# Building a routing list on VectorE: one tensor-scalar operation per row instead of broadcast tensor-tensor operations

### Which function is being tuned?

```python
x = x + _L0_attn_ref(_layernorm(x), ...)          # x: 2 x 2048 x 256
h = _layernorm(x)
logits = jnp.einsum('btd,ed->bte', h, router_w)
expert_ids = jnp.argmax(jax.nn.softmax(logits, axis=-1), axis=-1)
mask = jax.nn.one_hot(expert_ids, 8, dtype=x.dtype)
h = jnp.square(jax.nn.relu(jnp.einsum('btd,edh->ebth', h, expert_fc)))   # hidden width 1024
out_e = jnp.einsum('ebth,edh->ebtd', h, expert_proj)
x = x + jnp.einsum('ebtd,bte->btd', out_e, mask)
```

### Which lines change?

The slot part of a row becomes one tensor-scalar operation with two scalars per partition (compare with `hi_f`, multiply by `token_r`), and the row part one with one scalar (compare with `lo_f`). The buffer `slot_v` and its semaphore are gone. The five steps are 4, 8, 8, 8 and 4 rows long (before: 4, 4, 8, 8, 8). VectorE makes the row parts of rows 0 to 19, ScalarE those of rows 20 to 31, GpSimd none. The counts of fillers ahead of the steps stay 0, 2, 6, 0, 0.

```diff
--- before.py
+++ after.py
@@ -116,7 +116,6 @@
         xe = gate_cols[:, 14 * TT:16 * TT].rearrange("p (h d) -> p h d", h=2)
 
         far_v = gate_cols[:, 16 * TT:16 * TT + 12 * P].rearrange("p (r c) -> p r c", c=P)
-        slot_v = gate_cols[:, 0:NR * NSLOT].rearrange("p (r s) -> p r s", r=NR)
 
 
         mixer = ExitStack()
@@ -233,9 +232,7 @@
         s_cnt = sem("s_cnt")
         s_tot = sem("s_tot")
         s_pos = sem("s_pos")
-        s_hotv = sem("s_hotv")
         s_hot = sem("s_hot")
-        s_hotp = sem("s_hotp")
         s_hota = sem("s_hota")
         s_hots = sem("s_hots")
         s_slot = sem("s_slot")
@@ -262,8 +259,8 @@
 
         s_tick = sem("s_tick")
 
-        HOT = [slice(0, 4), slice(4, 8), slice(8, 16), slice(16, 24), slice(24, 32)]
-        HOT_V, HOT_S, HOT_G = 3, slice(16, 28), slice(28, 32)
+        HOT = [slice(0, 4), slice(4, 12), slice(12, 20), slice(20, 28), slice(28, 32)]
+        HOT_V, HOT_S = 3, slice(20, 32)
 
         block = ctx.enter_context(nc.Block(no_gpsimd_drain=True))
         QI = L // 4
@@ -422,12 +419,6 @@
 
             for dst, src in ((place_r, place_s), (tri_r, tri), (ones_r, ones)):
                 pool.tensor_scalar(dst[:], src[:], 1.0, 0.0, ALU.mult, ALU.add).then_inc(s_const, 1)
-
-
-            pool.wait_ge(s_pos, 1)
-            for r in range(HOT_G.start, HOT_G.stop):
-                last = pool.tensor_scalar(lo_hot[:, r, :], lane[:], lo_f[:, r:r + 1], None, ALU.is_equal)
-            last.then_inc(s_hotp, 1)
 
 
             pool.wait_ge(s_ids, 1)
@@ -986,8 +977,6 @@
                         pe.wait_ge(s_hot, n + 1)
                 if HOT_S.start <= r < HOT_S.stop and (r - HOT_S.start) % 4 == 0:
                     pe.wait_ge(s_hots, (r - HOT_S.start) // 4 + 1)
-                if r == HOT_G.start:
-                    pe.wait_ge(s_hotp, 1)
                 last = pe.matmul(bank[2][:, 0:NSLOT], lo_hot[:, r, :], slot_r[:, r, :],
                                  start=(r == 0), stop=(r == NR - 1))
             last.then_inc(s_slot, 1)
@@ -1265,17 +1254,13 @@
             dve.tensor_copy(lo_f[:], lo_i[:])
             dve.tensor_copy(hi_f[:], hi_i[:]).then_inc(s_pos, 1)
             dve.wait_ge(s_pos, 1)
-            for n, r in enumerate(HOT):
-                shape = [P, r.stop - r.start, NSLOT]
-                dve.tensor_tensor(slot_v[:, r, :], lane[:, 0:NSLOT].unsqueeze(1).to_broadcast(shape),
-                                  hi_f[:, r].unsqueeze(2).to_broadcast(shape), ALU.is_equal).then_inc(s_hotv, 1)
-                if n < HOT_V:
-                    rows_shape = [P, r.stop - r.start, P]
-                    dve.tensor_tensor(lo_hot[:, r, :], lane[:].unsqueeze(1).to_broadcast(rows_shape),
-                                      lo_f[:, r].unsqueeze(2).to_broadcast(rows_shape), ALU.is_equal)
-                dve.wait_ge(s_hotv, n + 1)
-                dve.tensor_tensor(slot_r[:, r, :], slot_v[:, r, :], token_r[:, r].unsqueeze(2).to_broadcast(shape),
-                                  ALU.mult).then_inc(s_hot, 1)
+            for n, step in enumerate(HOT):
+                for r in range(step.start, step.stop):
+                    if n < HOT_V:
+                        dve.tensor_scalar(lo_hot[:, r, :], lane[:], lo_f[:, r:r + 1], None, ALU.is_equal)
+                    last = dve.tensor_scalar(slot_r[:, r, :], lane[:, 0:NSLOT], hi_f[:, r:r + 1],
+                                             token_r[:, r:r + 1], ALU.is_equal, ALU.mult)
+                last.then_inc(s_hot, 1)
             dve.wait_ge(s_slot, 1)
             dve.tensor_scalar(ids[:], bank[2][:, 0:NSLOT], float(NTOK), None, ALU.add).then_inc(s_ids, 1)
```

### What does the profiler show before the change?

One profiled execution on the slowest core, in us unless ns is written; L12 is line 12 of the kernel. 1 busy time (PEld: TensorE's weight loads), 2 busy tenths in 40 slices (PEclk: granted clock), 3 DMA queues, 4 the chain that ended last, 5 costly groups with the idle time before them and its releaser, 6 DMA issues.

```text
span 410.2 us, 8881 instructions
## 1 busy us (share of the span) xinstructions
PE 389.4 (95%) x2909; PEld 356.3 (87%) x2909; DVE 265.9 (65%) x552; ACT 221.9 (54%) x441; POOL 230.3 (56%) x240
## 2 busy tenths in 40 slices
PE   3898999999998899999999999999999999999994
PEld 2677888757777658999999999999999999999994
DVE  4979674427778882565666765665676566567662
ACT  2555777324343251857645957645755764575542
POOL 5076586324335153396873587863684676368444
PEclk9999999989999998999999999999999999999998
DMA  7940000000211731135261044251152135100221
GB/s 236 358 175 1 2 2 1 2 0 2 107 79 46 261 139 28 27 129 170 42 238 50 21 140 157 82 202 52 35 199 98 29 89 196 52 21 26 60 53 40
DMA packets 13766, 37.38 MB, mean 91 GB/s; under 512 B 2604, under 2 KB 8111, under 8 KB 11696
## 3 DMA queue, kind: packets, MB, share of 16 engines
q1 hardware_dynamic: 9312, 26.81, 18.3%
q0 software_dynamic: 4064, 10.20, 8.9%
q10 hardware_dynamic: 368, 0.08, 0.1%
HBM read 28.53 MB, written 9.60 MB: 93 GB/s over the span
## 4 chain that ended last, share of the span: by engine, by line
PE 86%; DVE 7%; issue 2%; ACT 2%; POOL 1%; DMA 1%; DVEq 0%; ACTq 0%; POOLq 0%
PE bank L760 24%; PE bank L761 23%; PE bank L762 23%; PE bank L765 10%; PE bank L1000 2%; PE bank L807 2%; DVE xn L1077 1%; PE bank L910 1%; DMA ab_t_s<-ab_t_dram 1%; DVE hu L1092 1%; PE bank L991 1%; POOL xt_l L414 1%; DVE wh L1274 1%; PE bank L849 1%; PE bank L840 1%
## 5 line engine op out<-in xcount | busy, mean ns | idle before, releaser
L760 PE MATMUL bank<-wh,hid_l 128*128 128x256 f32 x320 | 92.3, 288 | 0.0
L760 PE MATMUL bank<-xe_h,wl 128*128 128x256 f32 x320 | 90.8, 284 | 0.0
L761 PE MATMUL bank<-xe_l,wh 128*128 128x256 f32 x320 | 90.7, 284 | 0.0
L762 PE MATMUL bank<-xe_h,wh 128*128 128x256 f32 x320 | 90.7, 284 | 0.0
L762 PE MATMUL bank<-wh,hid_h 128*128 128x256 f32 x320 | 90.7, 283 | 0.0
L761 PE MATMUL bank<-wl,hid_h 128*128 128x256 f32 x320 | 90.6, 283 | 0.0
L707 ACT ACTIVATE gate<-bank 128x512 f32<-128x512 f32 x80 | 47.6, 595 | 69.7 <-PE bank L762 69.7
L1300 DVE SCALAR_TENSOR_TENSOR bank<-bank,gate 128x512 f32<-128x512 f32 x80 | 55.9, 699 | 34.5 <-ACT gate L707 34.2
L380 POOL TENSOR_TENSOR wl<-wraw,wh 128x1024 fp32r<-128x1024 f32 x28 | 67.0, 2420 | 1.5 <-ACT wh L699 1.3
L760 PEld LDWEIGHTS bank<-xe_h,wl 128*128 128x128 f32 x320 | 61.5, 192 | 0.4 <-DVE xe_l L1293 0.4
L762 PEld LDWEIGHTS bank<-xe_h,wh 128*128 128x128 f32 x320 | 61.5, 192 | 0.0
(11 more groups left out here) (182 smaller groups left out, 729.3 us busy)
## 6 DMA issues: line engine op xcount, KB each, us to landing
wraw<-fc_dram SPq DMA_DIRECT2D x8, 1024.0 KB, 4.8
wraw<-proj_dram SPq DMA_DIRECT2D x8, 1024.0 KB, 5.0
x_rows<-rows SPq DMA_DIRECT2D x4, 1064.0 KB, 4.1
rows<-x_in_dram SPq DMA_DIRECT2D x6, 512.0 KB, 8.7
rows<-x_in_dram SPq DMA_DIRECT2D x4, 256.0 KB, 4.0
fetched<-x_rows,id_in POOLq DMA_INDIRECT x42, 2.9
out_dram<-gate,id_out POOLq DMA_INDIRECT x40
place_s<-place_dram SPq DMA_DIRECT2D x1, 264.0 KB, 4.9
```

What stands on the lines that cost most here:

```text
L760: pe.matmul(dst, lhs[1], rhs[0], start=start, stop=False)
L761: pe.matmul(dst, lhs[0], rhs[1], start=False, stop=False)
L762: return pe.matmul(dst, lhs[0], rhs[0], start=False, stop=stop)
```

### How fast was the old version?

| what | before |
| --- | --- |
| time, median of 3 (lowest to highest) | 410.18 us (410.11 to 410.36) |
| the profiled execution's own time, its span | 411.93 us, 410.2 us |
| PE, DVE, ACT, POOL busy, share of the span | 95%, 65%, 54%, 56% |
| granted TensorE clock, mean over the span | 0.987 |
| engines in the chain that ended last | PE 86%, DVE 7%, issue 2%, ACT 2%, POOL 1%, DMA 1% |
| transposes of the first tile (L1000) in that chain | from 163.34 us |
| one operation of L1287 in the stretch 156 to 166 us (two scalars, 128 x 256 f32) | 414 ns |
| GpSimd's four row parts (L429) | 148.56 us, 5.59 us |
| ScalarE's last group of row parts (L678) | ends 154.10 us |

### Faster or slower?

New time over old: 1.0142, so slower.

The changed kernel takes 416.09 us (median of 4 runs, 415.80 to 416.37) against 410.27 us before: a ratio of 1.0142, 95% interval 1.0123 to 1.0161. That is 5.8 us slower, where 411.0 us was forecast with a range up to 413.0.

The account below looks back on a forecast made before the run. VectorE's stream was taken as the bound: the list ends about 0.75 us later, fillers give back about 0.35 us or nothing, making +0.4 to +0.9 us; predicted 411.0 us, 80% range 410.2 to 413.0.

Parts of the forecast that it names:

- VectorE's sum for the list: VectorE's operations making the list parts: 32 slot operations at 0.112 us and 20 row operations at 0.193, 7.45 us against 6.98 before.
- Row 19, the last of the third step: Row 19 ready at 154.6 us on VectorE, then 20 list matmuls take 2.7 us, to 157.35; list ends 0.75 us later.
- The slot parts of the last 12 rows hide: VectorE's slot parts of the last 12 rows, ready at 155.95 us, hide behind TensorE's last 20 list matmuls.
- The clock: TensorE waits about 1.3 us before row 4, so its clock may fall earlier and stay low longer, for up to 3 us.
- The 22 fillers behind the list: TensorE's fillers, ending at 163.34 us, are binding; give back about 0.35 us if the clock rises as before, otherwise nothing.
- The case for 409.6 us: One-scalar fp32 compare at twice the rate: row 19 ready 1.3 us earlier, at 153.3; faster by over 0.2% given 0.08.
- GpSimd's four rows bounded nothing: The four rows removed from GpSimd in the list were said to have bounded nothing.

### Why was the prediction wrong?

VectorE makes two operands for each of the 32 rows of the list, a row part of 128 columns and a slot part of 50, and TensorE adds each row up with one matmul, the list matmul. Fillers are matmuls whose product nobody reads.

The main cause of the 5.8 us is that a slot operation of 50 columns with two scalars per partition holds VectorE for 0.21 us, not 0.11, so that the list matmuls get their operands later. The waiting TensorE then let its clock fall to 1.2 GHz inside the list. With the new slot parts alone put into the kernel before, it took 414.30 us, 4.1 over its 410.24; this holds both effects.

Three steps between medians add up to the loss. With per-row row parts and the new steps, but broadcast slot parts and enough fillers to keep the clock, the kernel took 411.24 us, 1.0 over the kernel before. With the narrow slot parts and enough fillers it took 413.94 us: 2.7 more. The changed kernel, with the original fillers, takes 416.09 us: 2.15 more, for the clock. The end of the list in one trace of each tells the same: counted from VectorE's first list operation it comes after 8.14 us before the change, then after 9.21 (1.07 more), 11.67 (2.46 more) and 12.91 (1.24 more). The 2.7 us are not the slot parts alone, as the clock also stayed up behind the list in the trace of the 411.24 us kernel and not in that of the 413.94 us one. The intervals of the ratios are 1.5 to 2 us wide, and by the ratios the last two steps are 2.4 and 2.5 us. So the row parts and steps are the smallest part, and which of the other two is larger stays open.

- *VectorE's sum for the list, 32 slot parts at 0.112 us and 20 row parts at 0.193, 7.45 us.* This term was mis-sized. The list took VectorE 10.92 us. The row part was right (0.20 against 0.193), the slot part was half of what it is (0.21 against 0.112), and 32 x 0.1 are 3.2 of the 3.5 us missing. The step that failed was to draw one line through 32 columns (0.09 us, no scalar per partition) and 256 columns (0.33 us, two of them), as if the form did not matter. Measured apart, at 50 columns an operation takes 0.094 us with constants, 0.156 to 0.168 with one scalar per partition, 0.216 with two; 128 columns take 0.196 with one and 0.256 with two. The line hid a second thing: a column costs only about 0.5 ns, half of the 1.04 assumed, so the wrong fixed cost and the wrong slope cancelled at 128 columns with one scalar and not at 50 with two. The Trainium skill, "VectorE: DVE Perf Modes", in its section on the perf-mode tiers, has the fp32 tensor-scalar operation from SBUF at twice the rate of the tensor-tensor one; the traces agree, with those 0.5 ns a column against 1.04 in the broadcast tensor-tensor compares of the kernel before (0.60 us for 512 columns, 1.13 for 1024). The Trainium skill, "VectorE: DVE Perf Modes", in its section on the TRN2 errata, puts an SBUF operation at 58 cycles plus its columns over the mode's factor, at 0.96 GHz, an estimate of (58 + 25) / 0.96 = 86 ns for 50 columns; the trace has 94 with constants, but 216 with two scalars per partition, and there the measurement decides.
- *Row 19, the last of the third step, ready after 6.1 us, and the list's end 0.75 us later than before.* Row 19 was ready after 8.3 us. That alone is 2.2 us more on the path, as the last 20 matmuls all wait for it. With these matmuls 1.7 us longer than forecast (4.43 against 2.7) it makes 0.75 + 2.2 + 1.7 = 4.65 of the 4.77 us by which the list ended later.
- *The slot parts of the last 12 rows hide.* In the changed kernel they do, but only because its list matmuls are slow. With more fillers and the full clock, TensorE waited 0.65 us for them.
- *The clock.* The prediction took the list at full clock as the likely case and kept an earlier fall, worth up to 3 us, as a tail. It was the case in the profiled execution: TensorE stood still for 2.12 us before row 4 (1.3 were foreseen), the clock fell at about 153.2 us, the last 20 list matmuls took 4.43 us instead of the forecast 2.7, and the clock came back at about 163.4. The mechanism was named rightly, but left out of the sum. Both directions were tested. More fillers in the changed kernel kept the clock up through the list and gave 2.15 us back; taking the eight fillers out of the kernel before, with VectorE unchanged, made its last 24 list matmuls take 4.70 instead of 3.26 us in the one trace and cost 3.0 us between medians (413.29 against 410.25). The Trainium skill, "TensorE: Matmul & The Clock Gate", in its section "What's actually happening", says that the low clock is the default and activity lifts it; the runs agree, since work without use made both kernels faster, by 2.15 and 3.0 us.
- *The 22 fillers behind the list, part of which ran at half the clock before, give back 0.35 us at best.* They were binding again, as said (they end at 166.68 us, the tokens are there at 165.20), but gave nothing back: from the first filler to the first transpose it is 6.95 us, against 6.74 before.
- *The case for 409.6 us, in which the one-scalar compare runs at twice the rate.* Half right: the columns do go at about twice the rate, but the scalar per partition costs 0.06 us on its own, and the row part came out at 0.20.
- *GpSimd's four rows bounded nothing.* This held: in the kernel before its four rows were done at 154.15 us, before the last matmuls needed them, from about 156.0 us on. No run took only these rows away from GpSimd, so whether that gains anything was not tested.

### What carries over to other kernels?

Price a short operation by its form as well as its width: take the distance between starts of operations with the same number of scalars per partition, and don't fit a line through different forms. Replacing a broadcast operation over eight rows (a compare of 400 columns and its multiply together took 1.09 us from start to start, so about 0.135 us a row) by one operation per row wins only if a row's operation costs less than its share, which the 0.21 us here did not. When a change makes TensorE wait ahead of a chain of small matmuls, count the granted clock as part of the price and test it by adding or removing filler matmuls.

### What did the runs show of the hardware?

A tensor-scalar operation on fp32 data from SBUF cost about 0.07 us, plus 0.06 us for each scalar per partition, plus 0.52 ns a column, over seven measured values from 50 to 256 columns. These are distances between starts in a stream; each operation itself lasts longer (338 ns for 128 columns with two scalars, where the next starts after 256). What inside the engine makes the 0.06 us was not looked for.

GpSimd's four row parts took 5.59 us in the kernel before and 3.24 us once VectorE's slot parts were tensor-scalar operations, with nothing changed in GpSimd's own code. It bounded nothing in either, and which of VectorE's operations held it up was not tested.

The moment at which TensorE's clock falls differed between executions of the same list. It fell at about 153.2 us in one (415.8 us), 6.3 us after VectorE's first list operation, and at about 152.4 us in another, 5.6 us after it, where it was back for the last matmuls (413.8 us). In the kernel before it fell at about 157.5 us, behind 24 list matmuls without a gap. The kernel with broadcast slot parts and the original fillers came out at 411.1 to 411.8 us (mean granted clock 0.993 to 0.995) or at 413.9 to 414.8 us (0.983 to 0.987), and once at 412.5. So this kernel's time differed by some 3 us from execution to execution with the clock; with enough fillers in the changed kernel, six runs lay within 0.6 us. Not every spread is the clock's: the kernel before took 412.6 to 413.6 us in 5 of 30 runs at a mean clock of 0.991 to 0.992, which runs at 409.9 us had too.
